# One-head graph attention moved from three blocks into one pipeline

### What is the reference?

```
xl = h @ Wl + bl;  xr = h @ Wr + br            # h: 6250 x 256, xl and xr: 6250 x 128
m = xl[src] + xr[dst] + edge_weight * We       # one row per edge
m = where(m > 0, m, 0.2 * m)
a = sum(m * att, axis=1)                       # one logit per edge
ex = exp(a - segment_max(a, dst)[dst])
out = segment_sum(ex / sum_of_its_segment * xl[src], dst)
```

### What does the change do?

For the one-head attention the three functions are replaced by one, `attention`. It gathers the rows into a ring of 16 groups in SBUF and keeps them there until their weighted sums are taken, 13 groups after their logits. The maximum is a running one: for each 32 steps (8 groups) five pieces of work find it, spread over five groups; the sum tables are scaled down when the maximum of the destinations that are still open rises. The weights go into the one-hot matrices, and the edge-weight term is a matmul. For this the masks of the four-head attention and one more row of each step are stored to DRAM, and the table H is saved to DRAM and brought back, since its space is needed. The diff, cut:

```diff
+BATCH, HOLD, LAG = 8, 16, 13
...
-            for k, d in ((1, mid), (3, step_first_d), (4, step_last_d)):
+            for k, d in ((1, mid), (3, step_first_d), (4, step_last_d), (5, step_ew_d)):
...
+def segment_weights(heads, masks_kept):
...
+            sp.wait_ge(masks_made.h, masks_made.at(1))
+            for k, rows in enumerate((mf, mb, same_f, same_b)):
+                sp.dma_start(masks_kept[:, k * P:(k + 1) * P].rearrange("(c p) e -> p c e", p=P), ce(rows)).then_inc(stored.h, 16)
+            sp.wait_ge(stored.h, stored.at(64))
...
+def weighted_sums(heads, width, h_kept_in):
...
+            sp.dma_start(h_kept_in[:, :], H[:, 0:ROWS]).then_inc(h_kept.h, 16)
...
+def attention(att, we):
+
+    both, W4 = DIM + 1, GROUP * P
+    B4, S = GROUP * both, BATCH * GROUP
+    R = [T2[:, ROWS + r * B4:ROWS + (r + 1) * B4] for r in range(12)] + [H[:, r * B4:(r + 1) * B4] for r in range(HOLD - 12)]
...
+        def _(gp):
+            for n in range(GROUPS):
...
+                if n >= HOLD:
+                    gp.wait_ge(sums_made.h, sums_made.done(n - HOLD))
+                for u in range(GROUP):
+                    k = step_of(n) + u
+                    gp.indirect_dma_start(part(R[n % HOLD], u, both)[:, 0:DIM], None, gather_d[:, :],
+                                          bass.IndirectOffsetOnAxis(ap=srci[:, k:k + 1], axis=0)).then_inc(rows_in[n % DEEP][u].h, 16)
+
+            def load(n, r):
+                sp.wait_ge(products_made.h, products_made.done(n - RING))
+                sp.dma_start(OT[r % RING], onehot_t_d[:, bass.ds(step_of(n) * P, W4)]).then_inc(tiles_in[r % RING].h, 16)
+                sp.dma_start(EW[r % RING], step_ew_d[bass.ds(step_of(n), GROUP), :]).then_inc(tiles_in[r % RING].h, 16)
...
+            def logits(n, j, r, bs):
+                pe.wait_ge(tiles_in[r % RING].h, tiles_in[r % RING].at(128 * j + (32 * (r // RING) + 32)))
+                pe.wait_ge(laid.h, laid.done(n - 2))
+                T_.matmul(bank(r % 2), EW[r % RING], spread_we, start=True, stop=False)
+                for u in range(GROUP):
+                    T_.matmul(part(bank(r % 2), u), part(OT[r % RING], u), T2[:, bass.ds(bs[u] * DIM, DIM)], start=False, stop=False)
+                for u in range(GROUP):
+                    pe.wait_ge(rows_in[r % DEEP][u].h, rows_in[r % DEEP][u].at(32 * j + (16 * (r // DEEP) + 16)))
+                    last = T_.matmul(part(bank(r % 2), u), ident[:, :], part(R[r], u, both)[:, 0:DIM], start=False, stop=u == GROUP - 1)
+                last.then_inc(products_made.h, 1)
+
+            def sums(m, r):
+                pe.wait_ge(hots_made.h, hots_made.done(m))
+                pe.wait_ge(added.h, added.done(m - 2))
+                for u in range(GROUP):
+                    last = T_.matmul(spot(r, u), part(O[r % RING], u), part(R[r % HOLD], u, both), start=True, stop=True)
+                last.then_inc(sums_made.h, 1)
+
+            def turn_piece(k, i, q):
+                if q == 0:
+                    pe.wait_ge(bounded.h, bounded.at(k + 1))
+                    T_.transpose(turned_lg, raw, ident[:, :]).then_inc(logits_turned.h, 1)
+                if q == 1:
+                    pe.wait_ge(run_maxima.h, run_maxima.at(k + 1))
...
+                    T_.transpose(ends_f, F[:, P - 1:P], ident[0:S, 0:S])
+                    T_.transpose(ends_b, F[:, 0:1], ident[0:S, 0:S]).then_inc(ends_turned.h, 1)
+                if q == 2:
+                    pe.wait_ge(chained.h, chained.at(k + 1))
...
+                    T_.transpose(back[:, 0:1], row_f[i][:, 0:S], ident[0:1, 0:1])
+                    T_.transpose(back[:, 1:2], row_b[:, 1:S + 1], ident[0:1, 0:1]).then_inc(carries_back.h, 1)
+                if q == 3:
+                    pe.wait_ge(joined.h, joined.at(k + 1))
...
+                    T_.transpose(maxima, F, ident[0:S, 0:S])
+                    T_.matmul(shared_p, ones[0:1, :], drop, start=True, stop=True).then_inc(maxima_back.h, 1)
...
+            def slot(j, r, first=False, tail=False):
+                n = j * HOLD + r
+                if not tail:
+                    if r % 2 == 0:
+                        bs = numbers_at(pe, brow, j * (HOLD * GROUP) + (r * GROUP + LEAD), 2 * GROUP, BLOCKS)
+                        held[:] = [bs]
+                    logits(n, j, r, held[0][r % 2 * GROUP:r % 2 * GROUP + GROUP])
+                if not first or r >= LAG:
+                    sums(n - LAG, (r - LAG) % HOLD)
+                if not first or r >= BATCH:
+                    if r % BATCH < 4:
+                        turn_piece(2 * j + (r // BATCH - 1), (r // BATCH + 1) % 2, r % BATCH)
...
+            def slot(j, r, first=False, tail=False):
+                n = j * HOLD + r
+                if not tail:
+                    act.wait_ge(products_made.h, products_made.done(n))
+                    act.wait_ge(logits_made.h, logits_made.done(n - 2))
+                    S_.activation(M[r % 2], bank(r % 2), ACT.Copy).then_inc(laid.h, 1)
+                if r % BATCH == 4 and (not first or r > BATCH):
+                    k = 2 * j + (r // BATCH - 1)
+                    act.wait_ge(less_maxima.h, less_maxima.at(k + 1))
+                    S_.activation(lg(k), lg(k), ACT.Exp).then_inc(exps_made.h, 1)
+                    S_.activation(factor, at_first, ACT.Exp, scale=shared[:, 0:1]).then_inc(factors_made.h, 1)
...
+            def reduce(n, r):
+                m = M[r % 2]
+                dve.wait_ge(laid.h, laid.done(n))
+                c.link(V.scalar_tensor_tensor(m, m, 0.2, m, ALU.mult, ALU.max))
+                c.link(V.tensor_tensor(split(m), split(m), every(att, GROUP), ALU.mult))
+                V.tensor_reduce(LG[:, bass.ds(step_of(n), GROUP)], split(m), AX.X, ALU.add).then_inc(logits_made.h, 1)
+
+            def softmax_piece(k, i, loads, q):
+                before_f, own_f = row_f[1 - i], row_f[i]
+                mask_f, mask_b, same_f, same_b = (part(masks[i], x) for x in range(4))
+                if q == 0:
+                    place = dloc[:, bass.ds(first_of(k), S)]
+                    V.tensor_scalar(breaks_b, came_on[0:1, bass.ds(first_of(k), S)], 0.0, None, ALU.add)
+                    c.link(V.tensor_scalar(valid, place, 0.0, None, ALU.is_ge))
+                    c.link(V.scalar_tensor_tensor(valid, place, float(P), valid, ALU.is_lt, ALU.mult))
+                    c.link(V.tensor_scalar(valid, valid, BIG, -BIG, ALU.mult, ALU.add))
+                    dve.wait_ge(logits_made.h, logits_made.done(k * BATCH + (BATCH - 1)))
+                    V.tensor_tensor(raw, lg(k), valid, ALU.add).then_inc(bounded.h, 1)
+                if q == 1:
+                    dve.wait_ge(steps_in[i].h, steps_in[i].at(loads))
+                    dve.wait_ge(logits_turned.h, logits_turned.at(k + 1))
+                    V.tensor_tensor_scan(F, mask_f, turned_lg, -BIG, ALU.add, ALU.max)
+                    c.link(V.tensor_tensor_scan(B[:, ::-1], mask_b[:, ::-1], turned_lg[:, ::-1], -BIG, ALU.add, ALU.max))
+                    V.tensor_tensor(F, F, B, ALU.max).then_inc(run_maxima.h, 1)
+                if q == 2:
+                    dve.wait_ge(ends_turned.h, ends_turned.at(k + 1))
+                    V.tensor_copy(own_f[:, 0:1], before_f[:, S:S + 1])
+                    V.tensor_tensor_scan(own_f[:, 1:S + 1], goes_on[0:1, bass.ds(first_of(k), S)], ends_f, before_f[:, S:S + 1], ALU.add, ALU.max)
+                    V.tensor_tensor_scan(row_b[:, 0:S][:, ::-1], breaks_b[:, ::-1], ends_b[:, ::-1],
+                                         -BIG, ALU.add, ALU.max).then_inc(chained.h, 1)
+                if q == 3:
+                    dve.wait_ge(carries_back.h, carries_back.at(k + 1))
+                    c.link(V.tensor_copy(carries, back))
+                    c.link(V.scalar_tensor_tensor(F, same_f, carries[:, 0:1], F, ALU.add, ALU.max))
+                    c.link(V.scalar_tensor_tensor(F, same_b, carries[:, 1:2], F, ALU.add, ALU.max))
+                    V.tensor_scalar(drop[:, 1:2], dloc[0:1, bass.ds(first_of(k), 1)], 0.0, None, ALU.add)
+                    c.link(V.tensor_tensor(drop[:, 0:1], own_f[:, 0:1], F[0:1, 0:1], ALU.subtract))
+                    V.tensor_scalar(drop[:, 0:1], drop[:, 0:1], 0.0, None, ALU.min).then_inc(joined.h, 1)
+                if q == 4:
+                    dve.wait_ge(maxima_back.h, maxima_back.at(k + 1))
+                    c.link(V.tensor_copy(shared, shared_p))
+                    V.tensor_scalar(at_first, pcol[:, :], shared[:, 1:2], None, ALU.is_equal)
+                    c.link(V.tensor_tensor(lg(k), raw, maxima, ALU.subtract))
+                    V.tensor_scalar(lg(k), lg(k), 0.0, None, ALU.min).then_inc(less_maxima.h, 1)
+
+            def hots(m, r, k=None):
+                if k is not None:
+                    dve.wait_ge(exps_made.h, exps_made.at(k + 1))
+                dve.wait_ge(sums_made.h, sums_made.done(m - RING))
+                for u in range(GROUP):
```

(205 more changed lines are left out.)

9 lines of the change are left out of this document (5 added, 4 removed).

### Where does the old version spend its time?

One profiled execution on the slowest core, in us unless ns is written; L12 is line 12 of the kernel. 1 busy time (PEld: TensorE's weight loads), 2 busy tenths in 40 slices (PEclk: granted clock), 3 DMA queues, 4 the chain that ended last, 5 costly groups with the idle time before them and its releaser, 6 DMA issues. The chain is left out here.

```text
span 10531.3 us, 180052 instructions
## 1 busy us (share of the span) xinstructions
PE 7386.3 (70%) x39345; PEld 6160.7 (58%) x39346; DVE 6770.1 (64%) x13904; ACT 2626.8 (25%) x8894; POOL 6778.0 (64%) x6913
## 2 busy tenths in 40 slices
PE   4954444448887677756667776666888788878877
PEld 4954444447666555544456665655666666656665
DVE  6854444454444899996655556666666666667666
ACT  2610000011111000016640000343434343424433
POOL 0068888857774477755547776325777577757776
PEclk7965656655556899989976665778999899989998
DMA  4356555543332577756635554433444444445444
GB/s 131 73 90 96 96 95 95 95 116 80 80 80 47 185 247 246 247 176 175 175 108 152 151 151 134 113 85 128 155 151 155 138 155 154 154 124 165 155 151 148
DMA packets 830409, 1435.75 MB, mean 136 GB/s; under 512 B 166916, under 2 KB 502640, under 8 KB 789840
## 3 DMA queue, kind: packets, MB, share of 16 engines
q1 hardware_dynamic: 533216, 981.22, 29.2%
q0 software_dynamic: 297072, 453.23, 19.8%
HBM read 1114.78 MB, written 320.00 MB: 136 GB/s over the span
## 5 line engine op out<-in xcount | busy, mean ns | idle before, releaser
L1706 POOL DMA_INDIRECT T<-gather_d,srci x1260 | 1220.8, 969 | 633.1 <-issue 381.8
L900 POOL DMA_INDIRECT added_d<-T,slots x832 | 1294.3, 1556 | 290.9 <-issue 217.5
L1706 POOL DMA_INDIRECT LG<-gather_d,srci x1248 | 1215.3, 974 | 380.3 <-issue 379.4
L1259 PE MATMUL PS<-T,ident 128*128 128x256 f32 (+1 forms) x3328 | 1085.8, 416 | 441.0 <-DMA T<-wide_d,srci 222.6
L1206 POOL DMA_INDIRECT T<-wide_d,srci x832 | 853.5, 1026 | 461.5 <-issue 241.9
L1257 PE MATMUL PS<-T 128*128 x3328 | 1010.7, 394 | 110.1 <-issue 73.3
L1259 PEld LDWEIGHTS PS<-T,ident 128*128 128x128 f32 x3328 | 677.6, 239 | 701.1 <-DMA T<-wide_d,srci 334.2
L1206 POOL DMA_INDIRECT T<-gather_d,srci x832 | 825.5, 992 | 358.4 <-issue 253.2
L993 POOL DMA_INDIRECT T<-gather_d,srci x832 | 808.1, 971 | 346.7 <-issue 253.3
L1490 PE MATMUL PS<-T 128*128 128x260 f32 (+1 forms) x3328 | 754.8, 382 | 385.4 <-DVEq L1551 345.6
L1469 POOL TENSOR_TENSOR T<-T,LG 128x256 f32<-128x256 f32 (+1 forms) x1050 | 540.8, 540 | 699.8 <-PE PS L1490 567.0
(11 more groups left out here) (263 smaller groups left out, 15154.1 us busy)
## 6 DMA issues: line engine op xcount, KB each, us to landing
T<-quads_d SPq DMA_DIRECT2D x315, 1024.0 KB
T<-edge_rows_d SPq DMA_DIRECT2D x210, 512.0 KB
edge_rows_d<-T SPq DMA_DIRECT2D x209, 512.0 KB, 3.3
T<-onehot_t_d SPq DMA_DIRECT2D x416, 256.0 KB
T<-edge_rows_d SPq DMA_DIRECT2D x210, 256.0 KB
onehot_t_d<-T SPq DMA_DIRECT2D x208, 256.0 KB, 3.4
edge_rows_d<-T SPq DMA_DIRECT2D x208, 256.0 KB, 2.1
T<-gather_d,srci POOLq DMA_INDIRECT x2924
```

The costliest lines, as they stand in the source:

```text
L900: gp.indirect_dma_start(added_d[u][:, :], bass.IndirectOffsetOnAxis(ap=slots[:, k:k + 1], axis=0), part(OUT[r], u), None, compute_op=ALU.a ...
L1259: last = T_.matmul(spot(r % RING, u), ident[:, :], part(R[r], u, width), start=False, stop=True)
L1706: gp.indirect_dma_start(part(R[n % DEEP], u), None, gather_d[:, :], bass.IndirectOffsetOnAxis(ap=srci[:, k:k + 1], axis=0)).then_inc(rows_ ...
```

### How fast was the old version?

| what | value |
|---|---|
| time, median of three runs | 10531.8 us |
| span of the profiled execution | 10531.3 us |
| TensorE (PE) busy | 7386.3 us, 70% |
| VectorE (DVE) busy | 6770.1 us, 64% |
| GpSimd (POOL) busy | 6778.0 us, 64% |
| ScalarE (ACT) busy | 2626.8 us, 25% |

### What was predicted before the run?

GpSimd, VectorE and TensorE all come close to 5.2 us a group, 5.5 with waits: 208 x 5.5 = 1,144 us, plus 50. So 1,615 - 1,194 - 20 saves about 400 us, giving 10,130 us, range 10,060 to 10,290.

### Did it help?

The kernel now needs 3.5% less time.

The kernel after the change takes 10157.94 us (median of four runs, 10154.97 to 10163.56), the one before 10531.25 us (10526.54 to 10538.52): a ratio of 0.9646, 95% interval 0.9635 to 0.9658, or 373.3 us less.

The account below looks back on a forecast made before the run.

Parts of the forecast that it names:

- 517.5 us for what goes: One-head stage: the separate pass for maxima and weighted sums, 517.5 us, goes if GpSimd still ends every group last.
- The whole stage: One-head attention before the change, gather loop plus maxima and weighted sums: about 1,615 us.
- A group of 5.5 us: Changed gather loop: three engines come close to 5.2 us, waits among them stretch a group of four to about 5.5 us.
- VectorE's 4.7 us: VectorE's work per group in the changed gather loop: some 4.7 us, from 3.1 us before.
- the four scaled one-hots: VectorE's added work per group in the changed gather loop: four scaled one-hots, estimated at 0.75 us.
- 0.9 with register loads: VectorE's share per group of the running maximum: an eighth of that work with register loads, 0.9 us.
- TensorE's 4.1 us: TensorE's work per group in the changed gather loop: about 4.1 us, judged from the four-head loop at clock 1.00.
- The step that failed: TensorE's granted clock in the one-head loop was to rise from 0.65 to near the four-head loop's 1.00.
- A condition that did not hold: One-head gather loop: the 517.5 us go only if GpSimd still ends every group last.
- The clearing and draining at 50 us: One-head stage: clearing the tables and draining 13 lagging groups adds 50 us to the loop.
- Saving the table and the masks and bringing the table back at 20 us: Saving table, masks and fifth step row, and reading the table back, costs about 20 us where not hidden.
- the 400 us forecast: Whole kernel: about 400 us saved, from 1,615 - 1,194 - 20.

### Why was the prediction right, and where it was off?

The prediction said 10,130 us, 10,060 to 10,290, for 10157.94 measured; the direction and the main cause were right, and several terms were not.

- Main cause. The kernel is 373 us faster because the separate pass for maxima and weighted sums is done inside the gather loop: of 544.0 us between the last gather and the end of the stage 54.3 us are left, while the loop grew by 95.9 us. It is work laid beside other work: over the whole run no engine's busy time fell by more than 154.2 us (GpSimd, 6778.0 to 6623.8; VectorE 6770.1 to 6733.2, TensorE 7386.3 to 7254.1). The stores to DRAM that the ring saves are a small part at most: with the stores of the gathered rows put back the kernel took 10185.4 us, only 27.5 us more. The loads of those rows were not put back. The prediction took 517.5 us for what goes, from the last store to the last load of rows; from the last gather to the end of the stage it was some 26 us longer. The whole stage was put at 1,615 us and took 1621.8.
- A group of 5.5 us, against 5.19 before. Over the whole loop it was 1173.7 / 208 = 5.64 us, in the steady part 5.75. The prediction saw that VectorE, TensorE and GpSimd would lie close together and that waits would stretch the group. VectorE's 4.7 us were 639.90 / 139.25 = 4.60, though its terms were off both ways: the four scaled one-hots took 1.14 us (157.9 us for 139 groups) instead of 0.75, and the running maximum about 0.5 us of busy time (4.60 against 4.11 us without it) instead of 0.9 with register loads. TensorE's 4.1 us were too low: the four sets of matmuls take 4.5 us at full clock, and with all that was at half clock 681.14 / 139.25 = 4.89.
- The step that failed: the prediction expected the loop's clock to rise from 0.65 to near the 1.00 of the four-head loop. It was 0.87. TensorE, which runs ahead of VectorE, has to stop for pieces of the running maximum, up to 4.9 us; after such a stop of 4.27 us nearly a whole group ran at 0.50, and its matmuls took 7.7 us instead of 4.5. With matmuls of no use put into these stops the clock was 0.95 and the kernel took 10112.7 us: 45 us less, and 51 us in the stage, for the part of the half clock that went. What the rest costs was not measured. The four-head loop, taken as the model, has no such stops: from 4000 to 4600 us TensorE's longest wait was 2.2 us. The length of the waits is not all there is to it, though: the one-head loop before stood at 0.64, and there none was over 1.6 us.
- A condition that did not hold: the gain was to come if GpSimd still ended every group last. After the change GpSimd waits 88.4 of 800 us for TensorE's weighted sums, and with half of the gathers left out the kernel took 10150.4 us, only 7.6 us less. The gathers no longer set the pace.
- A wait that nobody had priced: VectorE idles about 3.5 us each time its loop jumps back, once in 16 groups, and TensorE's longest stops begin there. The Trainium skill says in "Runtime: NRT & Kernel Launch", section "Instruction fetch mechanics", that a taken branch to a page outside the present window makes the engine fetch it before it can go on. The trace agrees in the place: 3.64 us ahead of the first instruction of a trip. It agrees in one thing more: in each of the nine waits of 5700 to 6500 us one packet of the DMA queue that the profile lists as q14, instruction, is moved (in the one shown, between 6077.3 and 6081.1 us), while the other packets of this queue come with no such wait of VectorE. Which engines the queue serves the profile does not say. With a trip of 32 groups instead of 16 the idle times in 800 us went from nine to five and the stage took 18.5 us less. That it is the fetch which sets the length of the wait was not shown.
- What sets the floor. With the running maximum left out, a group took 5.20 us, the pace of the gathers, and the kernel 10065.8 us. So the gathers are the floor, and VectorE and TensorE with the running maximum stand above it by 92 us. Filling TensorE's stops gave back 45 to 51 us of that. A trip of 32 groups gave 18.5 us of the stage by itself, but nothing in the stage once the stops were filled (1295.2 against 1295.4 us). These parts overlap, and how the rest divides was not shown.
- The clearing and draining at 50 us: the drain alone, from the last gather to the end, took 54.3 us. The clearing lies under the first gathers and is part of the loop's 1173.7 us.
- Saving the table and the masks and bringing the table back at 20 us: +0.8 us up to the stage and -0.1 us from its end to layer four. All of it is hidden.
- Not foreseen: layer four, whose code is the same, took 17.4 us more, so the total gain is smaller than the stage's 393.9 us.

In sum, against the 400 us forecast: the stage before was 7 us longer than taken, the loop and its drain 34 us longer (1228.0 instead of 1,194), the saves cost 19 us less, and layer four took 17 us more. 400 + 7 - 34 + 19 - 17 gives 375, the difference of the two spans. That the total came so close is in part luck: the errors of the loop and layer four were partly made up for by the saves that cost nothing and the longer stage.

### What carries over to other kernels?

When a second pass is folded into a loop that one engine bounds, price every other engine in it, and then the stops that they force on each other: here TensorE stopped for a few small VectorE operations, the loop's clock was 0.87 instead of 1.00, and filling the stops gave back 45 us. Look at the waits ahead of the first instruction of a loop's trip; if an engine on the pacing chain pays there, a longer trip is cheap to try; here it gave 18.5 us of the stage by itself and nothing beside the filled stops. The stores that the ring in SBUF saves were worth little here, where the gathers, VectorE and TensorE lie close together: 27.5 of 373 us.

### What did the runs show of the hardware that was not expected?

- The granted clock of the short stretches around one stop is 1.00 or 0.50, and 0.60 in the row between them. The Trainium skill states two levels in "TensorE: Matmul & The Clock Gate", section "Part 1: The HAM clock gate": 1.2 GHz when idle or cold, 2.4 GHz when busy. The trace agrees in the two levels. The cost was nearly a whole group at half clock, some 3.2 us (7.7 against 4.5), after a stop of 4.27 us.
- Matmuls without a use, put where TensorE would have stood, made the kernel 45 us faster (10157.9 to 10112.7 us).
- VectorE stood 3.25 to 4.05 us ahead of each of nine trips of a loop written out for 16 groups.
- The fourth layer, with the same code in every kernel, took 3351.1 us before, 3368.5 us after and 3360.8 to 3378.1 us in the other six. GpSimd's 2508 gathers there were busy 2436.1 us before and 2452.3 us after, 16.2 of the 17.4 us. Why a gather takes 6 ns more is open; a difference of some 15 us between kernels need not come from the part that was changed.
